# A graph network layer: edge steps without atoms, and eight atom pairs behind the last edge step

## What was changed

`ALONE = 5`: a table `places` gives each step its edge group g and its atom pair a. From step 13 on, every step whose g is divisible by five has no pair (a is -9): steps 15, 20, 25, 30, 35, 40, 45 and 50. The pair index then lags behind g, reaches 42 at step 49, and pairs 43 to 48 follow in steps without edges (g is -9), with one last step for the end of pair 48. All engines take their atom work from a in place of g.

```diff
+    ALONE = 5
...
+        places = []
+        for g in range(EGROUPS + 2):
+            alone = g > DIRECT + 2 and g % ALONE == 0
+            a = sum(1 for _, b in places if b >= 0)
+            places.append((g, -9 if alone else a))
+        while places[-1][1] < PAIRS:
+            places.append((-9, sum(1 for _, b in places if b >= 0)))
+
         def edges(step):
-            for g in range(EGROUPS + 2):
-                step(g, g < EGROUPS, 1 <= g <= EGROUPS, g >= 2)
+            for g, a in places:
+                step(g, a, 0 <= g < EGROUPS, 1 <= g <= EGROUPS, 2 <= g < EGROUPS + 2)
+
+        def atoms(a):
+            return 0 <= a < PAIRS, a == PAIRS
...
-            for g in range(1, EGROUPS):
+            for g, a in places[1:]:
                 for q in range(2):
-                    if g + 1 < PAIRS:
-                        next_x(g + 1, q)
-                    if q == 0 and g >= 2:
-                        store_xi(g - 2, 1)
-                store_xi(g - 1, 0)
-                if g >= 2:
+                    if 1 <= a and a + 1 < PAIRS:
+                        next_x(a + 1, q)
+                    if q == 0 and 2 <= a < PAIRS:
+                        store_xi(a - 2, 1)
+                if 1 <= a < PAIRS:
+                    store_xi(a - 1, 0)
+                if 2 <= g < EGROUPS:
                     next_edges(g)
...
-            def step(g, front, mid, back):
+            def step(g, a, front, mid, back):
                 p = g % 2
+                first, after = atoms(a)
...
-                    if front and u < UNITS - 1:
-                        atoms0(g, u + 1)
-                    elif front and g < PAIRS - 1:
-                        atoms0(g + 1, 0)
-                    if (front or u == 0 and mid) and not (g == 0 and u == 0):
-                        atoms1(g, u)
+                    if first and u < UNITS - 1:
+                        atoms0(a, u + 1)
+                    elif first and a < PAIRS - 1:
+                        atoms0(a + 1, 0)
+                    if (first or u == 0 and after) and not (a == 0 and u == 0):
+                        atoms1(a, u)
```

More of the change, by code:

```diff
@@ L370, in _ @@
                                      b.unsqueeze(0).to_broadcast((128, NRES, F))).then_inc(s_layer, 16)
[L371 to L374, removed]
+            store_xi(PAIRS - 2, 1)
+            store_xi(PAIRS - 1, 0)
+            store_xi(PAIRS - 1, 1)
             sp.wait_ge(s_X, UNITS * (PAIRS - 1))
@@ L643, in edge_j_ln @@
                 nc.scalar.activation(te[:, 1, :], ee[:, 1, :], ACT.Ln, bias=1.0).then_inc(s_ln2, 1)
-            def step(g, front, mid, back):
+            def step(g, a, front, mid, back):
                 p = g % 2
+                first, after = atoms(a)
                 for u in range(UNITS):
-                    step1 = (front or u < 2 and mid) and not (g == 0 and u < 2)
-                    if UNITS * g + u < CCHUNKS:
+                    step1 = (first or u < 2 and after) and not (a == 0 and u < 2)
+                    if g >= 0 and UNITS * g + u < CCHUNKS:
                         fill_table(UNITS * g + u)
                     if step1:
-                        atoms1_exp(g, u)
-                    if front:
-                        atoms0_exp(g, u)
+                        atoms1_exp(a, u)
+                    if first:
+                        atoms0_exp(a, u)
                     if step1:
-                        atoms1_ln(g, u)
-                    if front:
-                        atoms0_ln(g, u)
+                        atoms1_ln(a, u)
+                    if first:
+                        atoms0_ln(a, u)
                     if mid and u == 0:
@@ L853, in step @@
                 for u in range(UNITS):
-                    if (front or u < 2 and mid) and not (g == 0 and u < 2):
-                        v = UNITS * g + u - 2
+                    if (first or u < 2 and after) and not (a == 0 and u < 2):
+                        v = UNITS * a + u - 2
                         b, q = u % 2, 1 - u // 2
@@ L866, in step @@
                             in1=ps[:, 6 + b, :], op0=ALU.min, op1=ALU.max).then_inc(s_PU, 1)
-                    if front:
-                        v = UNITS * g + u
+                    if first:
+                        v = UNITS * a + u
                         dve.wait_ge(s_XL, v + 1)
-                        if not (g == 0 and u < 2):
+                        if not (a == 0 and u < 2):
                             dve.wait_ge(s_P, v - 1)
```

## The computation

```python
def ssp(x):
    return jax.nn.softplus(x) - LN2
xa = ssp(x)
g = rbf @ W_k2f
xi = ssp(xa @ W_i + b_i)
xj_feat = ssp(xa @ W_j + b_j)
pxj = g * xj_feat[idx_j]
xj = jax.ops.segment_sum(pxj, idx_i, num_segments=n_atoms)
m = xi + xj
for l in range(W_res1.shape[0]):          # three times
    y = ssp(m)
    m = m + (ssp(y @ W_res1[l] + b_res1[l]) @ W_res2[l] + b_res2[l])
m = ssp(m)
return _layernorm(x + u * x + (m @ W_out + b_out))
```

## Where the time went without the edit

| what | value |
|---|---|
| median of 3 runs | 2247.56 us (2246.45 to 2250.74) |
| profiled execution's own time | 2250.07 us |
| its span in the profile | 2248.3 us |
| granted TensorE clock, mean | 0.956 |
| busy: PE, DVE, ACT, POOL | 90%, 77%, 87%, 76% |
| first part: PE busy in 480 to 540 us | 59.58 of 60 us |
| PE busy in 680 to 740 us | 0.00 of 60 us |
| DMA share in 480 to 540 us, in 680 to 740 us | 0.98, 0.31 |

### Its profile

How to read it: one execution, slowest core, us unless ns; L and a number is a source line. 1 busy time by engine, 2 the same in 40 slices (tenths; PEclk the granted TensorE clock), 3 DMA queues, 4 the chain that set the end, 5 groups by cost and what they waited for, 6 DMA issues and landing times.

```text
span 2248.3 us, 39120 instructions
## 1 busy us (share of the span) xinstructions
PE 2016.7 (90%) x9573; PEld 1263.1 (56%) x9695; DVE 1721.1 (77%) x4310; ACT 1965.3 (87%) x3726; POOL 1710.7 (76%) x1863
## 2 busy tenths in 40 slices
PE   3777999999960499999999999999999999999996
PEld 2767998999960244444444444444444444444443
DVE  2566998999960288888888888888888888888886
ACT  2566998999950499999999999999999999999995
POOL 7772776777756456667988888888888888888886
PEclk8888999999985699999999999999999999999998
DMA  8999998999953222333333334433334334433331
GB/s 305 395 403 376 258 272 230 259 264 262 261 141 27 51 103 103 112 112 129 124 136 144 140 149 149 149 143 121 129 138 149 140 149 149 149 129 128 135 140 66
DMA packets 140329, 388.93 MB, mean 173 GB/s; under 512 B 18619, under 2 KB 52135, under 8 KB 135127
## 3 DMA queue, kind: packets, MB, share of 16 engines
q1 hardware_dynamic: 97079, 319.28, 39.6%
q0 software_dynamic: 34496, 25.72, 8.1%
q10 hardware_dynamic: 8672, 42.93, 4.7%
HBM read 228.70 MB, written 159.15 MB: 173 GB/s over the span
## 4 chain that ended last, share of the span: by engine, by line
ACT 46%; issue 16%; PE 2%; POOL 2%; ACTq 1%; DMA 1%; DVE 0%; POOLq 0%; SPq 0%; DVEq 0%
ACT e L680 27%; ACT t L691 19%; PE ps L1190 1%; POOL z L532 1%; ACTq L678 1%; PE ps L1199 1%; POOL message_sums L478 0%; DMA xi_nat<-atom_layer_results 0%; POOL rstd L521 0%; PE ps L1172 0%; ACTq L695 0%; DMA message_sums<-comb,rows 0%; DMA xj_nat<-message_sums 0%; DVE ug L942 0%; POOL x_ring L495 0%
## 5 line engine op out<-in xcount | busy, mean ns | idle before, releaser
L1190 PE MATMUL ps<-ug,w 128*128 128x512 f32 x2352 | 1145.2, 609 | 16.0 <-DVE ug L942 0.5
L942 DVE SCALAR_TENSOR_TENSOR ug<-t,ps 128x512 f32<-128x512 f32 x1176 | 772.5, 684 | 296.3 <-ACT t L691 281.9
L680 ACT ACTIVATE e<-ps 128x512 f32<-128x512 f32 x1372 | 785.2, 623 | 111.9 <-PE ps L1172 111.4
L1190 PEld LDWEIGHTS ps<-ug,w 128*128 128x128 f32 x2352 | 396.4, 188 | 569.3 <-DVE ug L942 480.4
L691 ACT ACTIVATE t<-e,expb 128x512 f32<-128x512 f32 x686 | 513.0, 755 | 1.6
L691 ACT ACTIVATE t<-e 128x512 f32<-128x512 f32 x686 | 451.0, 657 | 1.6
L478 POOL DMA_INDIRECT message_sums<-comb,rows x196 | 313.2, 1598 | 142.5 <-issue 139.8
L532 POOL TENSOR_SCALAR z<-z,rstd,shift 128x128 f32<-128x128 f32 x784 | 339.8, 456 | 20.8 <-POOL shift L527 20.8
L495 POOL TENSOR_TENSOR x_ring<-x_ring,u 128x1024 f32<-128x1024 f32 x98 | 230.6, 2383 | 93.0 <-DMA x_ring<-in_x_dram 93.0
L511 POOL TENSOR_TENSOR xj_nat<-xj_nat,xi_nat 128x1024 f32<-128x1024 f32 x78 | 184.8, 2369 | 141.0 <-DMA xi_nat<-atom_layer_results 141.0
L502 POOL TENSOR_TENSOR x_ring<-x_ring,brow 128x1024 f32<-128x1024 f32 x98 | 231.4, 2396 | 0.0
(11 more groups left out here) (121 smaller groups left out, 2442.1 us busy)
## 6 DMA issues: line engine op xcount, KB each, us to landing
x_ring<-in_x_dram SPq DMA_DIRECT2D x196, 512.0 KB, 5.6
xj_nat<-message_sums SPq DMA_DIRECT2D x98, 512.0 KB, 4.0
out_dram<-z SPq DMA_DIRECT2D x98, 512.0 KB, 2.6
message_sums<-start_rows ACTq DMA_DIRECT2D x40, 1024.0 KB
atom_layer_results<-z SPq DMA_DIRECT2D x78, 512.0 KB, 4.1
xi_nat<-atom_layer_results SPq DMA_DIRECT2D x78, 512.0 KB, 5.6
srow<-source_rows SPq DMA_DIRECT2D x49, 256.0 KB
message_sums<-z SPq DMA_DIRECT2D x20, 512.0 KB, 22.0
```

The costliest lines, as they stand in the source:

```text
L680: nc.scalar.activation(e[:, q, h * HALF:(h + 1) * HALF], ps[:, bank(s, q) + h, :], ACT.Exp, **kw).then_inc(s_exp, 1)
L942: nc.vector.scalar_tensor_tensor(out=target[:, q, half], in0=t[:, q, half], scalar=CAP, in1=ps[:, lo + h, :], op0=ALU.min, op1=ALU.max).th ...
L1190: nc.tensor.matmul(ps[:, bank(s, q) + h, :], w, ug[:, q, h * HALF:(h + 1) * HALF], start=bool(s % 2) and apart(s, q, h), stop=True, skip_g ...
```

## Measured

Change in run time: +1.2%.

| | before | after |
|---|---|---|
| median of 4 runs | 2249.15 us (2246.45 to 2251.36) | 2276.82 us (2273.83 to 2281.64) |
| span of the profiled execution | 2248.3 us | 2276.7 us |
| first scatter starts | 221.52 us | 223.82 us |
| scatter 33 starts | 594.83 us | 619.23 us |
| scatter 48, the last, starts | 748.90 us | 776.46 us |

The ratio is 1.0115, 95% interval 1.0097 to 1.0133: the change makes the kernel some 28 us slower. The spans differ by 28.4 us, and the last scatter starts 27.56 us later, so the loss is in the first part.

The account below looks back on a forecast made before the run. The prediction took the unbroken chain of 49 scatters to bound the first part. Late contention of 6 us less 4 to 6 us back gave 0 to 2 us later, so 2248 us, range 2240 to 2256.

Parts of the forecast that it names:

- the first part ends with the chain of scatters: First part: the 49 scatters end last, compute ends well ahead, so less idle compute time moves nothing that ends last.
- some 700 were forecast: End of compute in the first part after the change: near 700 us, still ahead of 758.
- cost some 6 us by meeting four more scatters: Late in the first part: four more scatters meet atom traffic, at 1.45 us each, 6 us.
- the price that was forecast for scatters beside atoms alone: Scatters beside atoms without gathers, late in the first part: 11.16 us each.
- the price of contention by amount: Scatters of the first part: each that meets atom traffic late costs 1.45 us more, lone steps estimated from the same difference.
- the term for the steps without atoms: Seven lone steps take atom traffic off earlier scatters: 0.6 to 0.9 us each, 4 to 6 us back.
- The way to slower that was named: Lone steps give nothing back, all nine quiet scatters slow to 11.16 us: 13 us in all, 2261 us; slower 0.22.

Follow-up runs that it names:

- the last experiment: The change with SyncE's loads in the old order, plus seven unread VectorE operations in each of the first seven lone steps: 2260.17 us, ratio 1.0026.

## Review

### Why the prediction was wrong

**That the first part ends with the chain of scatters, and not with the compute engines, was right.** A scatter is the four indirect DMAs with which GpSimd adds one edge group's messages to the table; 49 run one behind the other. After the change the last atom operation of VectorE is at 706.18 us (some 700 were forecast), and the last scatter starts at 776.46 us. Idle compute time shrank and bought nothing. The two chains are not quite separate, though: late in the first part TensorE waited twice, 12.6 us in all, for gathers that GpSimd issues between the scatters, so the late scatters held back the last edge steps.

**That the late pairs (the atom pairs moved behind the last edge step) cost some 6 us by meeting four more scatters was right in kind.** The five scatters that start between the last edge copy and the end of the atom work, 36 to 40, take (707.69 - 651.89) / 5 = 11.16 us each, the price that was forecast for scatters beside atoms alone. But the scatters were late already, so that two more met atoms and not four: from scatter 33 on, the loss grew by 3.2 us.

**The step that failed is the price of contention by amount, and with it the term for the steps without atoms.** The prediction took 1.45 us for each scatter that meets atom traffic, and by the same price gave 4 to 6 us back for the scatters beside steps without atoms, whose traffic is less. The stretch with those steps lost 21.2 us instead: from scatter 5 to scatter 33 a scatter took 12.08 us in place of 11.33, with less traffic on the DMA engines (243 GB/s in place of 257 in 500 to 560 us). The way to slower that was named, 2261 us by slower scatters at the end, was not the one that happened.

**The main cause, as far as the runs show it, is that the steps are moved by half their length against the scatters.** With the one other candidate taken out (transfers sent out together, below), the kernel was still 22 us slower than the kernel before, 2272.88 against 2250.77 us; with the steps without atoms set or stretched so that they move the others by nearly a whole step, or hardly at all, only 5 us of that were left. Before, the scatters run in step with the compute steps: of scatters 0 to 33, 27 have SyncE's block of four transfers (1.4 MB, once in each step) 8 us or more behind their start or within the last microsecond ahead of it, and take 11.09 us on the mean, about the 11.03 of a step. A step without atoms (a lone step) is shorter, and brings all later steps forward by 5.24 us. The block then goes out while the scatter is moving, and the next scatter may not be issued before this one has landed. Five steps with a lone one among them last 49.9 us, four and a half scatters of 11.1; from scatter 17 to 29 the scatters run four to such a stretch, 12.4 us each. With lone steps in neighbouring couples, ten steps last 100.0 us, nine scatters of 11.1, and nine run, 11.08 us each. In the table, in step means that the block lies in the place told above:

| kernel | scatters of 0 to 33 in step: number, mean | block 2 to 8 us behind the start: number, mean | scatters 5 to 33, mean | median |
|---|---|---|---|---|
| before | 27, 11.09 us | 3, 12.79 us | 11.33 us | 2249.15 us |
| the change | 3, 11.04 us | 23, 12.13 us | 12.08 us | 2276.82 us |
| transfers in the old order, single short lone steps | 6, 11.45 us | 16, 12.41 us | 12.06 us | 2272.88 us |
| the same, lone steps in couples | 23, 11.20 us | 8, 11.46 us | 11.14 us | 2258.23 us |
| the same, single lone steps as long as full ones | 21, 11.04 us | 8, 11.51 us | 11.14 us | 2260.17 us |

The places are worked out from the timelines of GpSimd and SyncE of one execution each, by the start of the block's `srow`; where two blocks go out beside one scatter, the first counts, and scatters with the block in neither place are left out. The last three rows carry the argument. A lone step moves the others by half a step, by nearly a whole one or (with a pause) hardly at all, and against the kernel before, timed beside each, they are slower by 22.1, 5.4 and 4.7 us. Each of the last two differs in one thing more, but not in the same: the couples make four places in place of eight, at which a fixed price for each would leave 11 us, and the pause leaves the DMA engines less to do, as the couples do not (217 and 263 GB/s against 240 in 500 to 560 us). Late pairs as such are not the cause: eight lone steps in one block at the end, with the same late pairs, took 2257.07 us against 2250.77 before.

What the table does not show is that the block's place sets the price by itself. In the last two rows a scatter with the block in its middle takes only 11.5 us, and a scatter that lasts as long as a step keeps its place by that alone. A run that shifts the steps by half and changes nothing else is missing.

**A second way to the same loss is in the change, too, but its share stays open.** At a lone step SyncE's queue waited for the edge buffer, and then sent two loads and two stores of 512 KB together; six of seven times a scatter beside that took 13.4 to 15.8 us. Sending transfers out together at seven steps of the kernel before, with no lone step, gave 2276.47 us, the whole loss; yet taking it out of the change left 2272.88 us against 2276.82, and those intervals overlap. The two do not add up: either is enough to throw the scatters out of step. No run kept the transfers together and took the shift away, so how much that would give back is open. The kernel before with a pause in seven of its steps (2267.35 us) does not decide it, as the pause came to 7.9 to 9.6 us, not to half a step.

The loss is waiting and not issuing: GpSimd was busy with the scatters' 196 DMAs for 311.6 us in place of 313.2, while its idle time just ahead of them grew from 142.5 to 169.3 us, 26.8 of the 28. What happens inside the DMA engines in that time is not shown, for nearly all of it is filed under "issue". The Trainium skill, in "DMA: Bandwidth & Descriptors", section "Issuing engines are not separate DMA queues", says that transfers started by SyncE and by GpSimd end up on the same 16 DMA engines and interleave there. This case is in line with it, in that SyncE's transfers slow GpSimd's: 12.1 to 12.8 us a scatter with the block in its middle, 11.0 to 11.1 with the block behind it, in the change and in the kernel before. The Trainium skill, in "Perfetto Trace Analysis", section "Optimization Strategy", says that a kernel with several regimes may gain from interleaving them. Here the atoms were moved so as to fill an idle stretch, and the kernel lost 28 us: the stretch's end was set by a chain that the compute engines do not carry, and the move disturbed that chain.

### What to carry to other kernels

For a chain of transfers, each waiting for the one before, it can matter when its neighbours on the DMA engines move, and not only how much they move: here less traffic went with slower scatters. Two repeating patterns of nearly equal length can settle into a cheap place against each other that no row names, as the scatters of 11.09 us and the steps of 11.03 us did. Before steps are shortened, lengthened or moved beside such a chain, lay its timeline over that of the other DMA queue, read the place of the one in the cycle of the other, and ask how far the change moves it and whether a whole number of the one still fits the new cycle of the other; a mean price per transfer misses this. A wait put ahead of other transfers in an in-order queue sends them out in one go later, which here cost as much by itself (2276.47 us against 2250.77).

### What the runs showed of the hardware that was not expected

The scatters of the kernel before settle to the length of a compute step (11.00 us from scatter 25 to 33 beside 11.03), though none waits for a step: the combined messages lie ready (when scatter 25 starts, VectorE has copied those of group 33), and GpSimd's idle time ahead of a scatter is filed under "issue", not under another engine. Without gathers and beside idle engines they take 9.7 us. Less traffic did not make them faster: at 243 GB/s they took longer than at 257. With lone steps they fell in with the longer cycle, four scatters in 49.9 us or nine in 100.0; why in whole numbers is not shown.

The place can, it seems, be lost by chance. With the program of before up to step 42, one execution had scatters 4 to 8 at 12.4 to 13.7 us, and 13 runs of the kernel before, timed beside the last experiment, lay between 2247.37 and 2268.92 us; so differences of a few microseconds in the first part need many runs.
